# Third layer's attention: value products for four units at a time, turned probabilities in a ring of three banks, queries rounded by GpSimd

### What does this kernel compute?

```python
def layer_norm(x, g, b):
    m = jnp.mean(x, axis=-1, keepdims=True)
    v = jnp.mean(jnp.square(x - m), axis=-1, keepdims=True)
    return (x - m) * jax.lax.rsqrt(v + EPS) * g + b
x = layer_norm(image_embeds, ln1_g, ln1_b)       # [4, 77, 128]
l = layer_norm(latents, ln2_g, ln2_b)            # [4, 512, 128]
q = l @ Wq                                       # 16 heads of 64
kv_in = jnp.concatenate([x, l], axis=1)          # 589 keys
k, v = jnp.split(kv_in @ Wkv, 2, axis=-1)
q, k, v = (to_heads(q), to_heads(k), to_heads(v))
scale = 1.0 / np.sqrt(np.sqrt(DIM_HEAD))
w = jnp.einsum('bhqd,bhkd->bhqk', q * scale, k * scale)
w = jax.nn.softmax(w.astype(jnp.float32), axis=-1)
out = jnp.einsum('bhqk,bhkd->bhqd', w, v)
return out.transpose(0, 2, 1, 3).reshape(B, S_lat, INNER) @ Wo
...
x = x + jnp.tanh(g_xattn[2]) * _L2_xattn_ref(ctx_1024, _layernorm(x, axis=-1), ...)
```

### Which lines change?

- The value products of four units are made in one go, all five chunks, after the first unit of the next four.
- The turned probabilities of a unit come in two pieces, now three chunks for VectorE and two for ScalarE, the latter in one copy in place of two. These pieces and the halves of the turned inverses take turns in a ring of PSUM banks 4, 5 and 7; TensorE waits for whoever took the piece that was three places earlier.
- The inverses are turned and multiplied in two halves.
- VectorE takes the maximum of the unit that is two ahead before it copies its piece, not after.
- From the third pair of a batch on, GpSimd and not ScalarE rounds the queries (four more passes of 64x512 for each pair).

The diff, cut to its core:

```diff
     CH = NT + 1
-    SPLIT = 2
+    SPLIT = 3
...
+        PLACES = (4, 5, 7)
+        PIECES = [piece for u in range(U) for piece in (("first", u, 0), ("last", u, 0), *(
+            (("inverse", u, (u - 3) % PU),) if (u - 3) % PU < 2 else ()))]
...
+        def piece_bank(part, u, half=0):
+            return PLACES[PIECES.index((part, u, half)) % len(PLACES)]
+
+        def inverse_at(pair, half):
+
+            return (PU if pair == 0 else 0) + 3 + half
+
...
+                                if hp >= 2 and copy == 0:
+                                    hold(pool, q_placed, n)
+                                    if j == 0:
+                                        hold(pool, widened, b * HP + hp - 1)
+                                    for c2, y2 in HALVES:
+                                        if c2 > 0:
+                                            hold(pool, q_high_ready, (b * HP + hp) * PARTS + 2 * j + 1)
+                                        nc.gpsimd.tensor_copy(q_high[c2:y2, hp % 2, j, :], qT[a:z, hp, :]).then_inc(q_high_ready, 1)
                                 if copy == 0:
                                     hold(pool, q_high_ready, (b * HP + hp) * PARTS + 2 * j + 2)
                                 if 2 * j + copy > 0 or hp == 1:
                                     hold(pool, q_placed, n)
                                 elif hp == 0:
                                     hold(pool, in_ready, b + 1)
-                                else:
+                                if hp >= 2:
                                     hold(pool, widened, b * HP + hp - 1)
                                 nc.gpsimd.tensor_tensor(q_low[c:y, hp % 2, j, :], qT[a:z, hp, :],
                                                         q_high[a:z, hp % 2, j, :].bitcast(F32), ALU.subtract).then_inc(q_placed, 1)
...
-                pe.sem_inc(dve_took, 1)
-                pe.sem_inc(act_took, 1)
+                pe.sem_inc(dve_took, 2)
+                pe.sem_inc(act_took, 2)
...
-                    def turn_probs(turn, u):
+                    def place_free(turn, first, part, u, half=0):
+
+                        at = PIECES.index((part, u, half)) - len(PLACES)
+                        if first and at >= 0 and PIECES[at][:2] == ("inverse", 3 if PIECES[at][2] == 0 else 4):
+                            at -= len(PLACES)
+                        part, u, half = PIECES[at]
+                        if at < 0:
+                            u = u - U
+                        if part == "first":
+                            hold(pe, dve_took, 2 + b * BU + turn * U + u + 1)
+                        elif part == "last":
+                            hold(pe, act_took, 2 + b * BU + turn * U + u + 1)
+                        else:
+                            hold(pe, divided, 1 + 2 * (b * HP + turn * 2 + (-1 if u < PU else 0)) + half + 1)
+
+                    def turn_probs(turn, u, first):
                         n = b * BU + turn * U + u
                         hold(pe, expd, 2 + n + 1)
-
-                        hold(pe, dve_took, n + 1)
                         for c in range(CH):
-                            if c == SPLIT:
-                                hold(pe, act_took, n + 1)
-                            bank = 4 if c < SPLIT else 5
+                            if c in (0, SPLIT):
+                                part = "last" if c else "first"
+                                place_free(turn, first, part, u)
                             at = (c if c < SPLIT else c - SPLIT) * P
                             rows = P if c < NT else CTX
-                            ins = nc.tensor.transpose(ps[0:rows, bank, at:at + P], probs[:, u % 2, c * P:c * P + rows], k.ident[:])
+                            ins = nc.tensor.transpose(ps[0:rows, piece_bank(part, u), at:at + P], probs[:, u % 2, c * P:c * P + rows],
+                                                      k.ident[:])
                             if c == SPLIT - 1 or c == CH - 1:
                                 ins.then_inc(turned, 1)
...
-                    def sums(turn, quad, chunks):
+                    def sums(turn, quad):
                         pair, i = quad // PQ, quad % PQ
                         n = b * BU + turn * U + quad * 4 + 3
-                        if 0 in chunks:
-                            hold(pe, dve_took, 1 + n + 1)
-                            hold(pe, act_took, 1 + n + 1)
-                            if i == 0:
-
-                                hold(pe, v_placed, b * HP + turn * 2 + pair + 1)
-                                hold(pe, taken, b * HP + turn * 2 + pair + 1)
-                        for c in chunks:
...
+                            hold(pe, taken, b * HP + turn * 2 + pair + 1)
+                        for c in range(CH):
                             n = P if c < NT else CTX
                             for j in range(2):
                                 ins = nc.tensor.matmul(ps[j * D:(j + 1) * D, 6, i * 2 * P:(i + 1) * 2 * P],
                                                        v_place[0:n, pair, c, j * D:(j + 1) * D],
                                                        probsT[0:n, quad % 2, j, c, :], start=(c == 0),
                                                        stop=(c == CH - 1), tile_position=(0, j * D))
-                        if CH - 1 in chunks:
-                            ins.then_inc(summed, 1)
-
-                    def turn_inverse(turn, pair):
+                        ins.then_inc(summed, 1)
+
+                    def turn_inverse(turn, pair, half):
                         hold(pe, widened, b * HP + turn * 2 + pair + 1)
-
-                        hold(pe, divided, b * HP + turn * 2 + pair + 1)
-                        for i in range(NT):
-                            ins = nc.tensor.transpose(ps[:, 7, i * P:(i + 1) * P],
-                                                      inverse_wide[:, pair, i].rearrange("p j d -> p (j d)"), k.ident[:])
+                        for i in range(2):
+                            ins = nc.tensor.transpose(ps[:, piece_bank("inverse", inverse_at(pair, half), half), i * P:(i + 1) * P],
+                                                      inverse_wide[:, pair, 2 * half + i].rearrange("p j d -> p (j d)"), k.ident[:])
                         ins.then_inc(inverse_turned, 1)
...
-                    SUMMED = ((0, 1), (2,), (3,), (4,))
...
                     def body(turn, first, last):
                         for u in range(U):
                             ahead(scores, turn, u + 2, last)
-                            turn_probs(turn, u)
-                            if u >= 4:
-                                sums(turn, u // 4 - 1, SUMMED[u % 4])
-                            elif not first:
-                                sums(turn - 1, QUADS - 1, SUMMED[u % 4])
-                            if u == PU + 3:
-                                turn_inverse(turn, 0)
-                            elif u == 3 and not first:
-                                turn_inverse(turn - 1, 1)
+                            turn_probs(turn, u, first)
+                            if u >= 4 and u % 4 == 0:
+                                sums(turn, u // 4 - 1)
+                            elif u == 0 and not first:
+                                sums(turn - 1, QUADS - 1)
+                            if u in (PU + 3, PU + 4):
+                                place_free(turn, first, "inverse", u, u - PU - 3)
+                                turn_inverse(turn, 0, u - PU - 3)
+                            elif u in (3, 4) and not first:
+                                place_free(turn, first, "inverse", u, u - 3)
+                                turn_inverse(turn - 1, 1, u - 3)
                         if last:
-                            sums(turn, QUADS - 1, range(CH))
-                            turn_inverse(turn, 1)
+                            sums(turn, QUADS - 1)
+                            hold(pe, act_took, 2 + b * BU + turn * U + U)
+                            turn_inverse(turn, 1, 0)
+                            hold(pe, divided, 1 + 2 * (b * HP + turn * 2 + 1) + 1)
+                            turn_inverse(turn, 1, 1)
 
...
-                        nc.scalar.copy(out[:, SPLIT:NT, :], ps[:, 5, 0:(NT - SPLIT) * P].rearrange("p (c n) -> p c n", n=P))
-                        nc.scalar.copy(out[0:CTX, NT, :], ps[0:CTX, 5, (NT - SPLIT) * P:(CH - SPLIT) * P]).then_inc(act_took, 1)
+                        nc.scalar.copy(out[:, SPLIT:CH, :],
+                                       ps[:, piece_bank("last", u), 0:(CH - SPLIT) * P].rearrange("p (c n) -> p c n", n=P)).then_inc(act_took, 1)
...
-                            if u == PU + 3:
+                            if u == PU + 1:
                                 take_sums(turn, 0)
-                            elif u == 3 and not first:
+                            elif u == 1 and not first:
                                 take_sums(turn - 1, 1)
```

(73 more changed lines are left out.)

### What does the profiler show before the change?

One profiled execution on the slowest core, in us unless ns is written; L12 is line 12 of the kernel. 1 busy time (PEld: TensorE's weight loads), 2 busy tenths in 40 slices (PEclk: granted clock), 3 DMA queues, 4 the chain that ended last, 5 costly groups with the idle time before them and its releaser, 6 DMA issues. The chain is left out here.

```text
span 2082.7 us, 42303 instructions
## 1 busy us (share of the span) xinstructions
PE 1813.3 (87%) x12540; PEld 1254.2 (60%) x12540; DVE 1253.3 (60%) x2875; ACT 1151.2 (55%) x2513; POOL 632.2 (30%) x552
## 2 busy tenths in 40 slices
PE   5679899788999997999999999899869879999664
PEld 3557655678888883665666566566545533333554
DVE  5633467528898876554554655555478767775432
ACT  4133346236666646885785787578427426666222
POOL 2000011027778753332231233223111031110065
PEclk9879989889999998999999999999979969999767
DMA  2300000000000000000000000000030000000022
GB/s 67 143 1 0 0 1 0 1 1 1 1 1 1 1 1 1 2 1 3 1 1 2 2 1 1 2 2 0 2 110 0 1 1 1 1 1 1 0 59 61
DMA packets 18801, 24.97 MB, mean 12 GB/s; under 512 B 2043, under 2 KB 15807, under 8 KB 17855
## 3 DMA queue, kind: packets, MB, share of 16 engines
q1 hardware_dynamic: 17599, 20.66, 2.9%
q0 software_dynamic: 1024, 2.10, 0.3%
HBM read 17.64 MB, written 5.11 MB: 11 GB/s over the span
## 5 line engine op out<-in xcount | busy, mean ns | idle before, releaser
L1350 POOL TENSOR_TENSOR l1f_sums<-l1f_sim 128x2048 f32<-128x2048 f32 x64 | 238.3, 3735 | 104.6 <-DVE l1f_chosen L1499 88.9
L1383 PE MATMUL ps<-l1f_diagonal,l1f_chosen 128*128 128x128 f32 x2048 | 239.5, 277 | 24.6 <-DVE l1f_chosen L1499 15.3
L1383 PEld LDWEIGHTS ps<-l1f_diagonal,l1f_chosen 128*128 128x128 f32 x2048 | 234.5, 193 | 35.5 <-DVE l1f_chosen L1499 18.1
L1942 DVE COPY l2x_probsT<-ps 128x256 f32<-128x256 f32 x256 | 108.6, 424 | 240.0 <-PE ps L1768 239.4
L1871 ACT ACTIVATE product_keys<-ps,l2x_neg_max 128x589 f32<-128x589 f32 x256 | 192.9, 754 | 68.5 <-DVE l2x_neg_max L1936 62.8
L1936 DVE TENSOR_REDUCE l2x_neg_max<-ps 128x1 f32<-128x589 f32 x256 | 194.3, 760 | 11.3 <-PE ps L1753 11.3
L1678 POOL TENSOR_TENSOR l2x_q_low<-early_experts,l2x_q_high 64x512 fp32r<-64x512 f32 x128 | 162.3, 1268 | 106.9 <-ACT l2x_q_high L1845 92.5
L1785 PE MATMUL ps<-l2x_probsT,product_keys 128*64 128x256 f32 (+1 forms) x1280 | 192.0, 398 | 1.0 <-ACT l2x_probsT L1880 1.0
L1768 PE MATMUL ps<-ident,product_keys 128*128 128x128 f32 (+1 forms) x1280 | 190.1, 278 | 2.4 <-ACT product_keys L1871 2.4
L2498 DVE TENSOR_REDUCE l3f_neg_max<-ps 128x2 f32<-128x1024 f32 x128 | 153.7, 1222 | 62.4 <-PE ps L2383 58.7
L1499 DVE SCALAR_TENSOR_TENSOR l1f_chosen<-l1f_sums,l1f_top,ps 128x1024 f32<-128x1024 f32 x128 | 157.5, 1271 | 33.5 <-ACT ps L1447 32.7
(11 more groups left out here) (435 smaller groups left out, 3474.4 us busy)
## 6 DMA issues: line engine op xcount, KB each, us to landing
early_experts<-in_l0f_w SPq DMA_DIRECT2D x2, 1024.0 KB
early_experts<-in_l3f_w SPq DMA_DIRECT2D x1, 2048.0 KB, 8.2
product_keys<-in_l3f_w SPq DMA_DIRECT2D x1, 2048.0 KB, 13.6
sorted_rows<-zeros SPq DMA_DIRECT2D x1, 1472.0 KB, 17.4
l3m_rows<-sorted_rows SPq DMA_DIRECT2D x4, 320.0 KB, 4.4
product_keys<-in_l1f_wq SPq DMA_DIRECT2D x1, 1024.0 KB, 7.2
product_keys<-in_l1f_wqT SPq DMA_DIRECT2D x1, 1024.0 KB, 9.1
sorted_y<-l3m_y SPq DMA_DIRECT2D x2, 512.0 KB, 3.4
```

The source lines that it names most:

```text
L1350: nc.gpsimd.tensor_tensor(sums[:, n % SUM_SLOTS].rearrange("p h (i j) -> p h i j", i=K), sim[:, t % 2, h:h + 2, :].unsqueeze(3).broadcast_ ...
L1383: ins = nc.tensor.matmul(TURNED[:, c * P:(c + 1) * P], chosen[:, n % CHOSEN_SLOTS, h % 2, c * P:(c + 1) * P], diagonal[:, t % 2, h, :], st ...
```

### How fast was the old version?

| | before |
|---|---|
| median of 3 runs | 2087.75 us (2086.16 to 2088.27) |
| profiled execution, its own time | 2084.51 us |
| profiled execution, span | 2082.7 us |
| busy over the span: PE / PEld / DVE / ACT / POOL | 1813.3 / 1254.2 / 1253.3 / 1151.2 / 632.2 us |
| stretch 1010 to 1140 us (inside this attention): PE / DVE / ACT / POOL | 128.28 / 70.39 / 98.23 / 40.50 us of 130.00, clock 1.00 |
| whole attention, first to last value product | 835.2 to 1489.3 us |

### Did it help?

The edit hardly moved the run time (+0.31%).

| | before | after |
|---|---|---|
| median | 2088.8 us (2085.46 to 2098.02, 20 runs) | 2096.25 us (2091.27 to 2100.57, 20 runs) |
| ratio after / before | | 1.0031, 95% interval 1.0022 to 1.004 |
| profiled execution: its own time, span | 2084.51, 2082.7 us | 2098.39, 2096.2 us |
| busy PE / DVE / ACT / POOL | 1813.3 / 1253.3 / 1151.2 / 632.2 us | 1797.0 / 1285.1 / 1043.6 / 690.2 us |

The kernel became slower, by 7.5 us or 0.3%. That is little, but the interval of the ratio lies above 1. TensorE is busy for 16 us less and ScalarE for 108 us less, and neither shows in the time.

A forecast was written before the change was run, and what follows sets the result against it. TensorE was taken as the limit: four units fall from 8.31 us to 7.4 by joined products, plus about 0.4 delay from the score loop, so 7.8; 0.5 saved 64 times is 32 us. Predicted 2056 us, range 2036 to 2078.

The forecast's parts named there:

- TensorE bounds the stage, and each product group that is joined to another saves about 0.29 us: Steady attention units: TensorE is full at clock 1.00; joining four groups takes 3 x 0.29 off 8.31, leaving 7.4 us.
- The loop of the two score buffers takes 2.85 us for two units and delays one of the four by 0.4: Units without products, about 1.3 us each: scores 1.0, maximum 0.76, exponential 0.75, hand-overs 0.35; one unit delayed about 0.4 us.
- The new ring lets this run: Units: the new bank ring and VectorE's maximum ahead of its copy make the join possible; VectorE stays below 1.95 a unit.
- 0.5 us saved for four units, 64 times: Attention units: four units take 7.8 us in place of 8.31, 64 times, 32 us in all.
- ScalarE's idle time is not on the path: Units: ScalarE is relieved of the rounding, but its idle time was not on the path; no size given.
- The rounding stays hidden on GpSimd: Each head pair: four more GpSimd passes beside four subtractions make 10.2 us within 16 to 17, so should stay hidden.
- late queries: Next pair's scores: GpSimd's rounding comes late, 1.6 us for each of 24 pairs, 39 us, giving 2095; slower overall 0.08.

### Why was the prediction wrong?

The forecast was 32 us faster; the kernel became 7.5 us slower. Two things went wrong. All of the forecast gain lay in the units, 0.5 us for each four of them: there TensorE's new waits took back all that the join saved, 1.05 us for four units, where the forecast had them take 0.4. And the batch ends, which the forecast left out, cost more than the units gave.

The main cause of the measured loss is the end of each of the four batches. There the output projection starts 1.0 us later after the last products (5.08 against 4.07 us), and at three of four ends TensorE's clock falls to 0.50, so that the next 64 matmuls take 9.01 and not 7.38 us. Together that is 4.0 + 4.9 = 8.9 us. The projections around the units took 0.7 us more in all, and the units between gave back only 1.1 us a batch, 4.4 us. That makes the attention 5.2 us longer in the profiled executions. The medians differ by 7.5 us; where the other 2 lie is open, as the parts outside the attention, which the diff does not touch, differ between executions by more than that. With the second half of the turned inverses in a bank of its own at the batch end, and nothing else changed, 9 us of the time went away (ratio to the kernel before 0.9987 against 1.0031).

Point by point:

- *TensorE bounds the stage, and each product group that is joined to another saves about 0.29 us.* Right in kind, and the saving was rather larger. A unit without products takes 1.19 us of TensorE when nothing stops it (1.3 in the forecast). By the starts in the trace, four units would take three times 1.19, then 1.36 from the last scores to the products and 2.31 for these, 7.24 us, and 0.2 for half an inverse. In the kernel before it was 8.31, so the join saves 0.36 us for each of three groups.
- *The loop of the two score buffers takes 2.85 us for two units and delays one of the four by 0.4.* This is the step that failed in the units, and the term that was too small. The loop took 3.06 us: 0.97 from scores to maximum, 0.98 to the exponential, 1.11 to the next scores. The scores had been put at 1.0, the maximum at 0.76, and the exponential at 0.75; the 0.35 for the rest was 0.2 short. The exponential started 0.21 after the maximum's end, and the next scores 0.36 after the exponential's, with the read of its accumulator (0.19) between them. Two bare units are 2.38 us, so the delay was 0.68 us (1.87 against 1.19; the forecast's own 2.85, less two units of 1.3, would even have given 0.25 and not 0.4), and 0.9 in the periods in which ScalarE also takes the sums (0.59 us) ahead of an exponential. With the maximum cut to half its keys the kernel took 15 us less, which shows that this latency and not TensorE's work set the pace of the bare units. With the products in two groups and not one, so that fewer bare units follow each other, it took 13 to 14 us less.
- *The new ring lets this run.* Half right. No harm of the changes around the join is shown: with the products back in four groups, ring and all else kept, the kernel took 2084.34 us, ratio 0.9978. Whether the join needs the ring was not tried. But the ring has a wait of its own in bare units, which the forecast had at nothing. The last piece of a unit needs the bank of the first piece of the unit before it, which VectorE copies only after its maximum, and the turning takes 0.87 us and not 0.73. In the period of 8.26 us the two waits, 0.68 and 0.14, are all that stands above TensorE's own 7.44.
- *0.5 us saved for four units, 64 times.* The average period in the second batch is 8.50 us before (119.06 us for 14) and 8.49 after (118.91 for 14). The saving of the join, 8.49 less 7.44 or 1.05 us, went wholly into waits. What the units did gain lies at the start of a batch, where there are no products yet: from the first scores to the first products it is 10.48 us and not 11.86. The loop there falls from 3.66 us (826.56 to 830.22) to 2.93 (829.98 to 832.91). In the kernel before VectorE copied first, so that the maximum started 1.70 us after the scores; after the change it is 0.96. The end of a batch took 0.4 back.
- *ScalarE's idle time is not on the path.* For the kernel before the trace agrees: TensorE waited for an exponential 12 times in the attention (12.1 us), always at the start of a batch. For the kernel after it is wrong: 68 times (30.2 us), and with the rounding put back on ScalarE it took 2122.54 us, 28 more.
- *The rounding stays hidden on GpSimd.* Right; no scores wait for queries in the trace. The way in which the time was said to become slower, late queries, was not the one by which it did.
- *The batch ends.* They are missing in the sum. The diff shows the cause of the later projection: the two halves fall on the same bank of the ring, so the second waits for the multiplication of the first. A bank of its own brought 0.86 of the 1.0 us back.

On the clock: in the 8 us ahead of the projection TensorE was busy for 4.44 us in the kernel after, which had three falls at four ends, and for 6.06 in the kernel before, which had none. With four product groups, whose last units are dense, it was 5.90 and there was none either. The mean granted clock over 10 to 34 executions of each kernel says the same: 0.9303 before, 0.9275 after, 0.9305 with four product groups and 0.9296 with the repaired end. Each of the three falls cost 1.63 us in the projection. The Trainium skill, in "TensorE: Matmul & The Clock Gate" (section "What's actually happening"), says that the gate is set by how busy the array has been recently; this trace agrees in so far as the falls came in the kernels with the smaller busy times. But among equal ends some had a fall and others not, and which it will be these figures do not tell.

The waits of the bare units come back at the same place in each period. The Trainium skill, in "Perfetto Trace Analysis" (section "Optimization Strategy"), reads such a repeated gap on the engine that should be full as a possible sign of too few buffers; this trace agrees in so far as each wait, up to 1.4 us, is for the exponential that frees one of two score buffers. A third buffer was not tried, as the eight banks are all in use.

### What carries over to other kernels?

Work that is spread thinly over a loop also covers the latency between engines. Before joining it into one block, add up the round trip of each buffer from the starts in the trace, hand-overs included, and compare it with what is left between two uses. Follow the change to the last turn of the loop too, where nothing covers a chain, and where thin work can cost clock for the dense work that follows.

### What was unexpected of the hardware?

- The clock's fall is a matter of odds here. Batch ends with equal instructions had it or not (3 of 4, 2 of 4, 1 of 4), and once it struck 4 us earlier, under the value products (4.04 and not 2.38 us).
- GpSimd's rounding of 64x512 costs what ScalarE's does: 0.61 us for one on average (96 in the kernel after) against 0.62 (32 there).
